# Building an edge-count matrix on TensorE by 32 target nodes at a time instead of 64

## The edit

A window is 32 targets wide instead of 64 (`WD`), so there are 100 windows, and the key one-hot and the PSUM sums have 800 columns instead of 1600, in two matmuls. A PSUM place takes two banks, and there are four places (`QS`), as many as windows in a block of 128 targets. A turn is two tiles (`TW`), and with it the one-hot buffers are two sets instead of three. The lists by tile have 1022 places instead of 768. TensorE reads the start of each window into registers: 40 before the loop, the others in groups of 20 between windows, where before it read all 51 ahead. VectorE goes on making both one-hots, and the order of copies, subtraction and stores stays as it was.

```diff
--- before.py
+++ after.py
@@ -47,7 +47,8 @@
 HID = 512
 HC = HID // P
 AE = 33
-WD = 64
+WD = 32
+QS = P // WD
 NW = NP // WD
 KEYS = NB * WD
 LAYERS = 3
@@ -62,9 +63,10 @@
 U_SCALE = float(np.sqrt(np.float32(1.0 / N)))
 CB = 512
 NCB = -(-NP // CB)
-LT = 768
+LT = 1022
 LC = 512
-TW = 3
+KR = NP // 2
+TW = 2
 TC = 4
 EC = 9
 ET = 3
@@ -80,6 +82,7 @@
 MM3 = 4 * NB + 2 * NCB
 EARLY = 2 * GB
 CALLS = 5
+RL = 20
 
 T = -(-E // P)
 EP = P * T
@@ -153,7 +156,7 @@
         pk = sb("pk", [P, NB], F32)
         carry_t = sb("carry_t", [P, 2, P + 1], F32)
         carry = sb("carry", [P, 2 * D], F32)
-        ranges = sb("ranges", [P, 64], I32)
+        ranges = sb("ranges", [P, NW + 4], I32)
         deg = sb("deg", [P, NB], F32)
         edge_sum = sb("edge_sum", [P, NB, D], F32)
         overflow = sb("overflow", [P, 1], I32)
@@ -197,7 +200,7 @@
         upto = sbb("upto", [P, P], F32)
         window_ends = sbb("window_ends", [P, 2], F32)
         lane = sbb("lane", [P, 1], F32)
-        key_row = sbb("key_row", [P, KEYS], F16)
+        key_row = sbb("key_row", [P, KR], F16)
         lane_row = sbb("lane_row", [P, P], F16)
         node = sbb("node", [P, 2, NB], F32)
         zeros = sbb("zeros", [P, 512], BF16)
@@ -604,7 +607,7 @@
 
             pool.sem_inc(s_tile, TW)
             pool.sem_inc(s_count, 1)
-            pool.sem_inc(s_part1, 2)
+            pool.sem_inc(s_part1, QS)
             pool.sem_inc(s_store0, 16)
             pool.sem_inc(s_store1, 16)
             pool.sem_inc(s_ef_mm, 3 * ET)
@@ -630,7 +633,7 @@
 
             nc.gpsimd.memset(ones[:], 1.0).then_inc(s_node, 1)
             nc.gpsimd.memset(zeros[:], 0.0).then_inc(s_const, 1)
-            nc.gpsimd.iota(key_row[:], [[1, KEYS]], base=0, channel_multiplier=0,
+            nc.gpsimd.iota(key_row[:], [[1, KR]], base=0, channel_multiplier=0,
                            allow_small_or_imprecise_dtypes=True).then_inc(s_const, 1)
             nc.gpsimd.iota(lane_row[:], [[1, P]], base=0, channel_multiplier=0,
                            allow_small_or_imprecise_dtypes=True).then_inc(s_const, 1)
@@ -740,7 +743,7 @@
             step(V.tensor_scalar(passed[:, 1, :], tile_ends[:, 0, :], window_ends[:, 1:2], None, ALU.is_le))
             step(V.tensor_reduce(bounds[:], passed[:], AX.X, ALU.add))
             step(V.tensor_tensor(steps[:], bounds[:, 1:2], bounds[:, 0:1], ALU.subtract))
-            step(V.tensor_scalar(steps[:], steps[:], 1.0 / TW, 1.0 / 3, ALU.mult, ALU.add))
+            step(V.tensor_scalar(steps[:], steps[:], 1.0 / TW, (TW - 1) / (2.0 * TW), ALU.mult, ALU.add))
             step(V.tensor_scalar(steps[:], steps[:], ROUND, None, ALU.add))
             step(V.tensor_scalar(steps[:], steps[:], -ROUND, 2.0, ALU.add, ALU.max))
             step(V.tensor_tensor(steps[:], steps[:], in_use[:], ALU.mult))
@@ -783,10 +786,10 @@
             V.tensor_copy(ranges[:, 1:NW + 1], bank(1)[:, P:P + NW]).then_inc(s_ranges, 1)
 
             V.tensor_copy(last_now[:, 0:1], dst_pt[:, T - 1:T])
-            step(V.tensor_scalar(last_now[:, 1:2], dst_pt[:, T - 1:T], -float(KEYS), None, ALU.add))
+            step(V.tensor_scalar(last_now[:, 1:2], dst_pt[:, T - 1:T], -float(KR), None, ALU.add))
             dve.wait_ge(s_const, 5)
             for k in range(2):
-                ins_ = V.tensor_scalar(row_below[:, k * KEYS:(k + 1) * KEYS], key_row[:], last_now[:, k:k + 1], None,
+                ins_ = V.tensor_scalar(row_below[:, k * KR:(k + 1) * KR], key_row[:], last_now[:, k:k + 1], None,
                                        ALU.is_ge)
             ins_.then_inc(s_row_below, 1)
             dve.wait_ge(s_ranges, 1)
@@ -801,7 +804,7 @@
                     at = (TW * i + j).with_bounds(min_val=0, max_val=LT - 1)
                     dve.wait_ge(s_tile, TW * i + (j + 1))
                     V.tensor_scalar(onehot_lane[:, j, :], lane_row[:], lane_at[:, ds(at, 1)], None, ALU.is_equal)
-                    V.tensor_scalar(onehot_key[:, j, :], key_row[:], key_at[:, ds(at, 1)], None,
+                    V.tensor_scalar(onehot_key[:, j, :], key_row[:, 0:KEYS], key_at[:, ds(at, 1)], None,
                                     ALU.is_equal).then_inc(s_oh, 1)
 
             dve.wait_ge(s_count, NB + 1)
@@ -1403,19 +1406,19 @@
             act.wait_ge(s_const, 6)
 
             def half(tile, h):
-                return tile[:].rearrange("p (k h d) -> p k h d", h=2, d=WD)[:, :, h, :]
+                return tile[:].rearrange("p (k h d) -> p k h d", h=QS, d=WD)[:, :, h, :]
 
             with act.Fori(0, NB) as b:
-                for h in range(2):
-                    now = psum[:, 2048 * h:2048 * h + KEYS].rearrange("p (k d) -> p k d", d=WD)
+                for h in range(QS):
+                    now = psum[:, 1024 * h:1024 * h + KEYS].rearrange("p (k d) -> p k d", d=WD)
                     act.wait_ge(s_prime, 1)
-                    act.wait_ge(s_win, 2 * b + (h + 1))
+                    act.wait_ge(s_win, QS * b + (h + 1))
                     if h == 0:
                         act.wait_ge(s_store0, 16 * b + 16)
                     act.wait_ge(s_prime, 1)
                     A.activation(half(part_now[0], h), now, ACT.Copy,
-                                 accum_out=sums[:, ds(2 * b + h, 1)]).then_inc(s_part0, 1)
-                    act.wait_ge(s_minus, 2 * b + (h + 1))
+                                 accum_out=sums[:, ds(QS * b + h, 1)]).then_inc(s_part0, 1)
+                    act.wait_ge(s_minus, QS * b + (h + 1))
                     if h == 0:
                         act.wait_ge(s_store1, 16 * b + 16)
                     act.wait_ge(s_prime, 1)
@@ -1428,9 +1431,9 @@
                             last = A.activation(below[:, k, :], rows, ACT.Relu, bias=node[:, k, ds(b, 1)], scale=-1.0,
                                                 accum_out=above[:, k, ds(b, 1)])
                         last.then_inc(s_count, 1)
-                act.wait_ge(s_part0, 2 * b + 2)
+                act.wait_ge(s_part0, QS * b + QS)
                 act.dma_start(at_part[0][ds(b, 1)].rearrange("a p n -> (a p) n"), part_now[0][:]).then_inc(s_store0, 16)
-                act.wait_ge(s_part1, 2 * b + 4)
+                act.wait_ge(s_part1, QS * b + 2 * QS)
                 act.dma_start(at_part[1][ds(b, 1)].rearrange("a p n -> (a p) n"), part_now[1][:]).then_inc(s_store1, 16)
 
             def split(n, source, at, groups=None, between=None):
@@ -1750,11 +1753,19 @@
                 mm = T_.matmul(bank(0)[:, b:b + 1], row_below[:, b * P:(b + 1) * P], one16[:], start=True, stop=True)
             mm.then_inc(s_row_count, 1)
             tables(1, LC, LT)
-            regs = [pe.alloc_register(f"start_{w}") for w in range(NW + 1)]
+            regs = {}
+
+            def read_starts(lo):
+                now = range(lo, min(NW + 1, lo + RL))
+                for w in now:
+                    if w >= 2 * RL:
+                        nc.free_register(regs[w - 2 * RL])
+                    regs[w] = pe.alloc_register(f"start_{w}")
+                pe.load([regs[w] for w in now], ranges[0:1, now.start:now.stop])
+
             pe.wait_ge(s_ranges, 1)
-            for lo in range(0, NW + 1, 26):
-                part = slice(lo, min(NW + 1, lo + 26))
-                pe.load(regs[part], ranges[0:1, part])
+            read_starts(0)
+            read_starts(RL)
             pe.wait_ge(s_tables, 2)
             pe.wait_ge(s_row_idx, 1)
 
@@ -1765,31 +1776,32 @@
                     pe.wait_ge(s_prime, 1)
                     pe.wait_ge(s_oh, TW * m + (j + 1))
                     for lo, hi in chunks:
-                        mm = T_.matmul(psum[:, 2048 * h + lo:2048 * h + hi], onehot_lane[:, j, :], onehot_key[:, j, lo:hi],
+                        mm = T_.matmul(psum[:, 1024 * h + lo:1024 * h + hi], onehot_lane[:, j, :], onehot_key[:, j, lo:hi],
                                        start=(start and j == 0), stop=False, skip_group_check=True)
                     mm.then_inc(s_tile, 1)
 
             def without_first_part(b, h):
                 pe.wait_ge(s_prime, 1)
-                pe.wait_ge(s_part0, 2 * b + h)
-                rows = part_now[0][:].rearrange("p (k h d) -> p k h d", h=2, d=WD)[:, :, 1 - h, :]
+                pe.wait_ge(s_part0, QS * b + h)
+                last = (h - 1) % QS
+                rows = part_now[0][:].rearrange("p (k h d) -> p k h d", h=QS, d=WD)[:, :, last, :]
                 for lo, hi in chunks:
-                    mm = T_.matmul(psum[:, 2048 * (1 - h) + lo:2048 * (1 - h) + hi], minus_one[:],
+                    mm = T_.matmul(psum[:, 1024 * last + lo:1024 * last + hi], minus_one[:],
                                    rows[:, lo // WD:hi // WD, :], start=False, stop=True, skip_group_check=True)
                 mm.then_inc(s_minus, 1)
 
             def window(b, h, lo, hi, first):
                 pe.wait_ge(s_prime, 1)
-                pe.wait_ge(s_part1, 2 * b + (h + 1))
+                pe.wait_ge(s_part1, QS * b + (h + 1))
```

(8 more changed lines are left out.)

## What the kernel has to compute

```python
# N = 3125 nodes, E = 50000 edges, D = 128; dst is sorted, dst = int(3125 * uniform ** 2)
def _segment_sum(src, seg, n):
    return jax.ops.segment_sum(src, seg, n)
...
    x = _layernorm(x + _L0_gnn_ref(x, edge_index, L0_gnn_W1, L0_gnn_b1, L0_gnn_W2, L0_gnn_b2), axis=-1)
    x = _layernorm(x + _L1_gnn_ref(x, edge_index, edge_attr_32, ...), axis=-1)
    x = _layernorm(x + _L2_gnn_ref(x, src, dst, L2_gnn_W1, L2_gnn_b1, L2_gnn_W2, L2_gnn_b2), axis=-1)
    x = _layernorm(x + _L3_gnn_ref(x, src, dst, ...), axis=-1)
# each of the layers holds segment sums of this kind:
        msg = jax.ops.segment_sum(h[src], dst, num_segments=n_nodes)
```

## Baseline

| what | value |
|---|---|
| time, median of 3 runs (range) | 3108.17 us (3107.96 to 3112.82) |
| time of the profiled execution | 3108.74 us |
| span of the profile | 3106.9 us |
| first matmul of the count build | at 33.4 us |
| last window's second copy | at 440.4 us |
| L1768, the count matmuls | x1968, 350.8 us busy on TensorE |
| L1777, `without_first_part`, longest wait group | PE for ACT, 15.0 us in 60 to 400 us |

### Profiler output for the unedited kernel

The page is one execution under the profiler, slowest core; times in us unless marked ns, Lnnn a source line. Parts: engine busy times, 40 slices in busy tenths (PEclk is TensorE's granted clock), DMA queues, the critical chain, the costliest instruction groups (busy, mean ns, idle before and its releaser), DMA issues.

```text
span 3106.9 us, 48402 instructions
## 1 busy us (share of the span) xinstructions
PE 2314.4 (74%) x11965; PEld 1333.0 (43%) x11965; DVE 2017.3 (65%) x6348; ACT 768.9 (25%) x1597; POOL 1291.8 (42%) x1342
## 2 busy tenths in 40 slices
PE   7999869999896999756666777665568676665582
PEld 3444435675464656433333444333334433333351
DVE  7999766647535345665565786656567865555676
ACT  0245652252113112200000152111112611111122
POOL 4000000000300000777777527777775277777741
PEclk9999989999898999877777888777778887777796
DMA  4123348626652544655555316555553165555521
GB/s 136 64 105 124 132 152 252 236 74 231 219 178 88 188 172 171 208 190 197 195 200 190 116 62 215 199 200 194 191 198 99 66 230 196 196 199 198 190 80 42
DMA packets 151739, 510.46 MB, mean 164 GB/s; under 512 B 32178, under 2 KB 51664, under 8 KB 150720
## 3 DMA queue, kind: packets, MB, share of 16 engines
q1 hardware_dynamic: 94254, 348.26, 31.8%
q0 software_dynamic: 43536, 93.43, 10.8%
q10 hardware_dynamic: 13826, 67.12, 5.4%
HBM read 278.56 MB, written 230.13 MB: 164 GB/s over the span
## 4 chain that ended last, share of the span: by engine, by line
PE 32%; DVE 18%; issue 16%; POOL 15%; DMA 12%; ACT 5%; DVEq 2%; ACTq 0%; POOLq 0%; SPq 0%
POOL rows_g L688 15%; PE psum L1834 13%; DMA rows_g<-a_dram,idx_now 10%; PE psum L1768 8%; DVE run L1231 3%; DVE run L875 2%; DVE run L1228 2%; PE psum L2088 2%; DMA at_part<-part_now 1%; PE psum L1866 1%; PE psum L1777 1%; PE psum L2065 1%; PE psum L1924 1%; DVE hs L1277 1%; ACT hs L1442 1%
## 5 line engine op out<-in xcount | busy, mean ns | idle before, releaser
L688 POOL DMA_INDIRECT rows_g<-a_dram,idx_now x1173 | 1135.3, 968 | 813.6 <-DMA a_dram<-g 457.2
L1834 PE MATMUL psum<-hs,slab 128*128 128x384 bf16 x6600 | 1173.1, 339 | 52.5 <-DVE hs L857 46.4
L1834 PEld LDWEIGHTS psum<-hs,slab 128*128 128x128 bf16 x6600 | 672.8, 102 | 570.9 <-issue 181.9
L1228 DVE SCALAR_TENSOR_TENSOR run<-run,mask_pt,rows_g 128x128 f32<-128x128 f32 x1170 | 406.4, 347 | 503.8 <-DMA rows_g<-a_dram,idx_now 482.7
L1231 DVE SCALAR_TENSOR_TENSOR run<-run,mask_pt,rows_g 128x128 f32<-128x128 f32 x1170 | 404.1, 345 | 0.0
L2025 PE MATMUL psum<-identity,std_now 128*128 128x128 f32 x75 | 33.8, 450 | 469.6 <-ACT std_now L1654 469.6
L1768 PE MATMUL psum<-onehot_key,onehot_lane 128*128 128x512 bf16 (+1 forms) x1968 | 350.8, 335 | 9.0 <-issue 7.6
L804 DVE TENSOR_SCALAR onehot_key<-key_row,key_at 128x1600 bf16<-128x1600 f16 x492 | 310.4, 631 | 0.0
L1651 ACT ACT_TABLE_LOAD x48 | 61.6, 1283 | 717.7 <-DVE var_tmp L1192 717.7
L1768 PEld LDWEIGHTS psum<-onehot_key,onehot_lane 128*128 128x128 bf16 x1968 | 157.0, 98 | 186.0 <-DVE onehot_key L804 21.5
L2025 PEld LDWEIGHTS psum<-identity,std_now 128*128 128x128 f32 x75 | 13.3, 177 | 495.5 <-ACT std_now L1654 495.1
(11 more groups left out here) (338 smaller groups left out, 2744.2 us busy)
## 6 DMA issues: line engine op xcount, KB each, us to landing
slab<-at_part SPq DMA_DIRECT2D x200, 800.0 KB, 5.3
scan_dram<-run SPq DMA_DIRECT2D x291, 512.0 KB, 2.8
at_part<-part_now ACTq DMA_DIRECT2D x50, 800.0 KB, 4.0
sums_dram<-run ACTq DMA_DIRECT2D x43, 576.0 KB, 5.2
rows_g<-a_dram,idx_now POOLq DMA_INDIRECT x1173
rows_g<-in_attr SPq DMA_DIRECT2D x43, 148.5 KB
a_dram<-g SPq DMA_DIRECT2D x15, 320.0 KB, 2.6
agg<-sel_dram SPq DMA_DIRECT2D x3, 1600.0 KB, 8.4
```

Source lines behind the costliest of these rows:

```text
L688: nc.gpsimd.indirect_dma_start(rows_g[:, slot, j, :], None, a_dram, bass.IndirectOffsetOnAxis(ap=idx_now[:, slot, j:j + 1], axis=0)).then_ ...
L1228: V.scalar_tensor_tensor(at[:, 0:D], before[:, 0:D], mark, rows, ALU.add, ALU.max).then_inc(s_run, 1)
L1834: T_.matmul(ps[:, 0:3 * D], counts[:, k * P:(k + 1) * P], hs[:, k, at:at + 3, :].rearrange("p s f -> p (s f)"), start=(k == 0), stop=False ...
```

## Forecast, written ahead of the run

The one-hot buffers' round trip was to bound the count build: 363 us for tiles, 75 per-block, 15 subtraction, 8 register reads, about 460 us where 407 stood, plus 50. Forecast 3158 us, 3110 to 3200 in 8 of 10 cases; slower 0.78.

## On the chip

The edit cost 1.9% of the run time.

The changed kernel takes 3165.35 us (median, 3162.55 to 3174.22) against 3108.07 us: the ratio is 1.0191, with a 95% interval of 1.0178 to 1.0203. It is slower by 57 us, and the span of the profile grows alike, from 3106.9 to 3164.0 us.

What follows compares the result with a forecast made beforehand.

Steps and rivals of the forecast that it cites:

- 550 tiles: Count build: 100 windows and turns of two were estimated to make 550 tiles, where the kernel before made 492.
- A buffer's round trip: One-hot buffers between VectorE and TensorE: 1.3 us for two tiles, 0.66 us each against about 0.70 before; 363 us in all.
- two hand-overs: Between TensorE and VectorE in the count build: about 0.3 us until VectorE starts, about 0.1 us back to TensorE.
- The one-hots: VectorE in the count build: a tile's key one-hot falls from 0.63 to about 0.42 us; the lane one-hot takes 0.16.
- ScalarE's chain per window: ScalarE's copies in the count build: 2.4 us per window, four times per block, fitting beside four tiles (2.7 us).
- The wait for the store: Between blocks of the count build: 3.6 us from second copy to next first copy doesn't shrink; short windows hide less.
- 3 us on all 25 blocks: Count build: store wait together with the edge counts on ScalarE, 3 us for each block, 75 us in all.
- 4 x 0.15: Count build: the subtraction costs 0.15 us per window, 15 us in all; a block has four windows.
- The clock: TensorE's granted clock might fall as TensorE idles, adding tens of microseconds; named as a risk.
- Register reads: TensorE reading window starts into registers between windows of the count build: 8 us.
- The strongest case for the other side: Round trip doesn't bind: dense blocks about 45 us less, late store-bound blocks some 28 us more, about 3091 us; faster 0.16.

## Afterwards

### Why the prediction was right, and where its terms were off

**The outcome and its cause.** The kernel got slower by 57 us (ratio 1.0191), all of it in the count build, for two reasons of about the same size. Halving a tile's columns brought next to nothing (0.71 us per tile instead of 0.74), because the change also cut the one-hot buffers from three sets to two, and then the round trip of a buffer between VectorE and TensorE sets the pace, while the tiles grew from 492 to 550; beside that, more and shorter windows wait more for the store. The two were parted by giving both kernels a second set of the copies' buffer, so that neither waits for its stores. The kernel before then takes 3087.7 us (18 us less) and the changed kernel 3118.5 us (47 us less). Set against the kernel before of the same chip, they lie at 18.4 us under and 9.4 us over: 28 us of the 57 remain without any wait for a store, and the other 29 are the grown wait, with the lower clock that came along with it. By pace and tiles alone I would estimate 24 of the 28 us (550 tiles at 0.707 us, less 492 at 0.741). With a third set of one-hot buffers added, in turns of three tiles, the 28 us are gone too: that kernel took 3086.9 us.

**A buffer's round trip, forecast as the limit at 0.66 us per tile: right as the limit, its size too small.** A buffer goes through 0.34 us of matmuls, 0.59 us of one-hots and two hand-overs. In the changed kernel's first window it took 1.41 us for two tiles, 0.71 us each; I had put the hand-overs at 0.4 us together, and they are about 0.5. Over 550 tiles that is some 26 us too little. In blocks 2 to 4 the pace was 67.9 us for 96 tiles, 0.71 us, against 68.9 us for 93, 0.74 us, before, where I had put 0.70. Two runs confirm that it is the number of sets. The old windows with two sets took 1.00 us per tile in those blocks, not 0.74, and made the kernel 75 us slower than before. The narrow windows with three sets took 0.53 us there (0.50 in a long window), and the kernel ran 28 us faster than the changed one in spite of 696 tiles instead of 550. Sets and tiles in a turn changed together in these runs, but a fixed cost for each turn doesn't explain them: with 800 columns a turn of three took only 0.08 us more than a turn of two (1.50 and 1.42 us), less than the 0.42 us of its third key one-hot. The Trainium skill, in "Perfetto Trace Analysis", section "Optimization Strategy", says that one and the same gap repeating on the engine that should be saturated can mean that there isn't the memory to give the next tile its place, by the number of buffers or the sizes of tiles. The trace of the changed kernel's first window agrees: 0.2 us on TensorE before every tile.

**The one-hots, forecast at 0.42 us for 800 columns: right.** The row says 422 ns, against 631 ns for 1600. Half the columns save a third of the time; what is left after the part by columns is 213 ns per instruction (631 less twice the 209 that separate them, if the time goes in a straight line with the columns). The Trainium skill's "VectorE: DVE Perf Modes", in the section "The TRN2 errata — SBUF-src ops pay a fixed extra latency per instruction", describes a fixed cost per instruction that many small tiles pay each time. The two durations agree with that.

**550 tiles: right,** by the count of the one-hots.

**ScalarE's chain per window, forecast at 2.4 us and as fitting beside four tiles: right.** Where the clock was at 2.4 GHz in a late block, the first copy began 1.65 us before the second (404.36 and 406.01), and the second took 0.82 us. (For the kernel before I had read 1.4 us for the second copy, where the row has 1.49.)

**The wait for the store, forecast as the part that doesn't shrink: right.** From second copy to next first copy it is 3.60 us as before, and 2.77 us of it is idle. ScalarE waited 59.9 us for it in 21 blocks instead of 28.5 us in 11. I put 3 us on all 25 blocks, with the edge counts in it. A late block of 16 tiles took 14.5 us at the full clock, where the terms of my sum give 14.2 (16 x 0.66, 3, and 4 x 0.15); at the measured pace they would give 15.0, so the 3 us are a little much even there. In the first four blocks no copy waited for a store at all, and the 12 us that I put there were hardly spent: 182 tiles at the measured pace make 129 of the 133.9 us.

**The clock, named as a risk and left out of the sum: this is the step that missed.** In late blocks the granted clock fell to a mean of 0.78, where blocks of 16 tiles took 15.2 to 15.7 us instead of 14.5. That is about 1 us in a dozen blocks. TensorE had stood for over 2 us behind the store before it fell there, and with the wait taken away it stayed at 1.00 in the late blocks. It didn't fall each time: in one block TensorE stood as long (2.21 us) and kept 1.00. So I had noted a cause apart that was a consequence of the wait already in the sum.

**Register reads, forecast at 8 us: too big.** The three reads of 20 starts between windows took 1.36 to 1.37 us each on TensorE's queue and the last read, of one, 0.31 us, 4.4 us in all. Ahead of the loop the reads of 40 starts took 2.9 us where those of 51 took 8.2, and the first count weight load came 2.9 us earlier (30.5 instead of 33.4 us), though the longer lists by tile had put TensorE's last matmul before it 2.7 us later (28.22 instead of 25.53).

**How near the number came is in part luck.** The terms of my sum give 134.5 us for the first four blocks, and they took 133.9: a pace too small by 0.05 us per tile was made up by 3 us per block for a wait that wasn't there yet. For the 21 others they give 326.5 us with the register reads, and they took 336.4, by the pace and the clock. The build grew by 63 us, where my terms add up to 54 and I wrote 50; the earlier start and 3 us less after the build brought that down to 57.

**The strongest case for the other side, 3091 us with dense blocks at 0.50 us per tile and the late ones held by the store: wrong for this kernel.** It needed the round trip not to bind. The kernel with three sets and the wait for the store kept comes nearest to it and took 3136.8 us, with 696 tiles; no run had 550 tiles at 0.50 us, so the price of that case stays untested.

**Not settled.** Narrow windows with both costs removed (3086.9 us) and old windows with the second copy buffer alone (3087.7 us) come out alike. The narrow ones are 27 us ahead at the end of block 4 (140.1 against 166.9 us) and lose most of that in the late blocks, 13.1 against 10.4 us, where two turns of three tiles, the least that a window takes, make 24 tiles in a block, and the old windows have 12. Why the clock kept 1.00 behind some of the waits stays open. Whether another number of sets at two tiles a turn does better wasn't found: with four sets at addresses held in registers the kernel took 3184.7 us, as TensorE's work on the addresses (about 1.5 us per two tiles) took more than the sets gave.

### What to carry to other kernels

When a tile's work is halved, add up the whole round trip of a buffer (consumer, hand-over, producer, hand-over), divide it by the number of sets, and compare that with each engine's own time; the work shrinks and the hand-overs don't, so smaller tiles want more sets, not fewer. Then look at what is paid once per block and was hidden behind the larger work, such as a store that has to land before its buffer is written again: it shows more with each piece of work that gets shorter. In a timeline, take the distance of start times and not the idle column, since a wait of 0.1 or 0.2 us may not be marked there.

### What the runs showed of the hardware that I had not expected

- Matmul operands at addresses held in registers made TensorE's sequencer the limit: 1375 register operations, mostly of 46 ns, for 1100 matmuls, 0.79 us of "issue" before a turn and 0.23 us between its tiles, and a turn of two small tiles at about 1.5 us instead of 1.42 us with the sets at fixed addresses.
- Reading starts into registers varied widely on TensorE's queue: 2.3 us and 5.9 us for 26 and 25 of them in the kernel before, 1.37 us for 20 between the windows of the changed one and 0.31 us for a single one.
- The two hand-overs between TensorE and VectorE took about 0.5 us together at both widths: 1.41 us less 0.34 and 0.59 us of work with 800 columns, 1.96 us less 0.68 and 0.80 us with 1600.
